# Last feed-forward of a two-layer gated transformer block: the first bias laid into the PSUM banks by single-row products, two squares on another engine, new orders

## The edit

1. The bias `b1` is no longer added by VectorE. VectorE inverts the token factor (`invert`), TensorE turns that column into a row on all partitions (`turn_factors`), ScalarE copies it to SBUF (`keep_factors`), and `add_bias` on TensorE lays `b1[n] / from_q` into the bank by a product with one row of contraction, row 32*n for block n. `first_product` then accumulates onto it, and GELU reads the bank with `scale=from_q`.
2. The squares of blocks 1 and 3 of tile 1 are taken by VectorE (`square_half`); the other six stay on ScalarE.
3. The lists of calls are reordered on TensorE, ScalarE, VectorE and GpSimd, in this stage and in those before it; some `keep_clock`, `keep_warm` and `keep_started` calls change number and place. Nine late weight pieces (`w11`, `w12`, `d0`, `w13`, `w20`, `d2`, `d3`, `w22`, `w23`) go to other `raw` buffers, and `set_unseen` waits for `h_done` instead of `silu_done`.

The diff, with the reorders of the earlier stages left out:

```diff
@@ -268,12 +268,16 @@
     xq = sb(stay, "xq", [P, D], BF16, **far)
     xqt = sb(stay, "xqt", [P, DC, P], BF16, **far)
     junk1 = sb(stay, "junk1", [P, D], BF16, **far)
+    squares = sb(stay, "squares", [P, D], BF16, **far)
     NS = 4
+    SQUARED = [(0, n) for n in range(NS)] + [(1, 0), (1, 2)]
     am = sb(stay, "am", [P, TT, NS], **far)
     sq1 = [sb(stay, f"sq1_{i}", [P, TT, NS], **far) for i in range(2)]
     am1, sq_sum, vf, rinv, amn, ramn, to_q, from_q = (
         [sb(stay, f"{n}{i}", [P, TT], **far) for i in range(2)]
         for n in ("am1", "sq_sum", "vf", "rinv", "amn", "ramn", "to_q", "from_q"))
+    per_from_q = sb(stay, "per_from_q", [P, TT], **far)
+    row_from_q = [sb(stay, f"row_from_q{t}", [P, P], **far) for t in range(TT)]
 
 
     B = [stay.enter_context(nc.psum_tensor(f"bank{i}", [P, 512], F32)) for i in range(8)]
@@ -283,6 +287,7 @@
     S1, PT1, O1, W = B[0:3], B[4:6], B[6:8], B[7]
     XT, HQT, Y1 = B[6:8], B[4:6], B[6:8]
     H = [[B[3], B[6], B[3], B[6]], B[0:4]]
+    RQ = [B[3][:, 0:P], B[0][:, 0:P]]
 
 
     units = [(g, qb) for g in range(HKV) for qb in range(TT)]
...
@@ -938,18 +947,31 @@
                 last = pe.transpose(bf(XT[t])[:, k * P:(k + 1) * P], xq[:, k * P:(k + 1) * P], ident_bf[:])
             last.then_inc(XT_full, 1)
 
+        def turn_factors(t):
+
+            pe.wait_ge(per_done, t + 1)
+            if t == 1:
+                pe.wait_ge(exp1_done, 2 * 2 * E1)
+            pe.transpose(RQ[t], per_from_q[:, t:t + 1].to_broadcast([P, P]), ident[:]).then_inc(RQ_full, 1)
+
+        def add_bias(t, blocks_of_h):
+
+            pe.wait_ge(row_done, t + 1)
+            pe.wait_ge(late_arrived, 2 * 16)
+            if t == 0:
+                pe.wait_ge(*((gelu_done, 2) if blocks_of_h[0] == 2 else (xqt_done, 1)))
+            if t == 1:
+                pe.wait_ge(gelu_done, NS)
+            for n in blocks_of_h:
+                pe.matmul(H[t][n][:], row_from_q[t][32 * n:32 * n + 1, :], b1[32 * n:32 * n + 1, n * 512:(n + 1) * 512],
+                          start=True, stop=False)
+
         def first_product(t, n):
             if n == 0:
                 pe.wait_ge(xqt_done, t + 1)
                 pe.wait_ge(w_first, len(ORDER))
-            if t == 1 and n < 3:
-                pe.wait_ge(exp1_done, 2 * 2 * E1)
-            if t == 0 and n >= 2:
-                pe.wait_ge(hb_done, n - 1)
-            if t == 1 and n == 3:
-                pe.wait_ge(hb_done, NS)
             for k in range(DC):
-                last = pe.matmul(H[t][n][:], xqt[:, k, :], w1t[:, k, n * 512:(n + 1) * 512], start=k == 0, stop=k == DC - 1)
+                last = pe.matmul(H[t][n][:], xqt[:, k, :], w1t[:, k, n * 512:(n + 1) * 512], start=False, stop=k == DC - 1)
             last.then_inc(H_full, 1)
 
         def keep_warm():
...
+        values1(0)
+        keep_clock(1, B[3])
         turn_l1(1)
         scores1(3)
         turn_probs1(4)
+        keep_clock(1, B[3])
         turn_probs1(5)
         values1(1)
-        keep_clock(1, B[3])
         scores1(4)
         turn_probs1(6)
+        keep_clock(1, B[3])
         turn_probs1(7)
+        sum_values()
         values1(2)
         values1(3)
-        keep_clock(1, B[3])
         scores1(5)
         keep_clock(1, B[3])
         turn_probs1(8)
+        keep_clock(1, B[3])
+        scores1(6)
+        turn_probs1(9)
+        turn_probs1(10)
         turn_outputs(0)
-        turn_probs1(9)
-        sum_values()
-        scores1(6)
         keep_clock(1, B[3])
-        turn_probs1(10)
+        values1(4)
         turn_probs1(11)
-        values1(4)
         scores1(7)
         turn_probs1(12)
         turn_probs1(13)
+        keep_clock(1, B[3])
         values1(5)
         turn_probs1(14)
-        turn_xq(0)
         turn_probs1(15)
         values1(6)
+        turn_xq(0)
+        turn_factors(0)
         values1(7)
+        add_bias(0, (0, 1))
         first_product(0, 0)
         turn_outputs(1)
         first_product(0, 1)
+        add_bias(0, (2, 3))
         first_product(0, 2)
-        keep_clock(11, PT1[0])
+        keep_clock(0, PT1[0])
         first_product(0, 3)
+        turn_factors(1)
         turn_xq(1)
+        add_bias(1, (0, 1, 2, 3))
         first_product(1, 0)
         first_product(1, 1)
         first_product(1, 2)
         first_product(1, 3)
-        keep_clock(12, PT1[0])
-        keep_clock(4, Y1[1])
+        keep_clock(4, PT1[0])
+        keep_clock(5, Y1[1])
         turn_hq(0, 0)
         turn_hq(0, 1)
-        keep_clock(6, Y1[1])
+        keep_clock(1, Y1[1])
         second_product(0, 0)
         second_product(0, 1)
         turn_hq(1, 0)
...
@@ -1336,15 +1366,19 @@
             after(act, H_full, NS * t)
             act.activation(xqt[:].rearrange("p k q -> p (k q)"), XT[t][:].bitcast(BF16)[:, 0:D], ACT.Copy).then_inc(xqt_done, 1)
 
+        def keep_factors(t):
+            act.wait_ge(RQ_full, t + 1)
+            act.activation(row_from_q[t][:], RQ[t], ACT.Copy).then_inc(row_done, 1)
+
         def gelu(t, n):
-            own = hf[t][:, n * 512:(n + 1) * 512]
-            act.wait_ge(hb_done, NS * t + n + 1)
-            act.activation(own, own, ACT.Gelu).then_inc(gelu_done, 1)
+            act.wait_ge(per_done, t + 1)
+            act.wait_ge(H_full, NS * t + n + 1)
+            act.activation(hf[t][:, n * 512:(n + 1) * 512], H[t][n][:], ACT.Gelu, scale=from_q[0][:, t:t + 1]).then_inc(gelu_done, 1)
 
         def square_h(t, n):
             act.wait_ge(gelu_done, NS * t + n + 1)
             act.wait_ge(fx_sq, TT)
-            after(act, h_sq, NS * t + n)
+            after(act, h_sq, SQUARED.index((t, n)))
             act.activation(junk1[:], hf[t][:, n * 512:(n + 1) * 512], ACT.Square,
                            accum_out=sq1[1][:, t, n:n + 1]).then_inc(h_sq, 1)
 
...
-        keep_probs1(15)
         keep_outputs1(1)
         gelu(0, 0)
+        gelu(0, 1)
         square_x(1)
-        gelu(0, 1)
         square_h(0, 0)
+        square_h(0, 1)
         gelu(0, 2)
+        square_h(0, 2)
+        keep_factors(1)
+        gelu(0, 3)
         keep_xq(1)
-        square_h(0, 1)
-        gelu(0, 3)
-        square_h(0, 2)
         square_h(0, 3)
         gelu(1, 0)
+        gelu(1, 1)
         square_h(1, 0)
-        gelu(1, 1)
         gelu(1, 2)
         gelu(1, 3)
-        square_h(1, 1)
+        keep_hq(0, 0)
         square_h(1, 2)
-        keep_hq(0, 0)
-        square_h(1, 3)
         keep_hq(0, 1)
         scale_h()
         keep_hq(1, 0)
...
@@ -1810,20 +1844,25 @@
             after(dve, XT_full, t)
             dve.tensor_scalar(xq[:], xs[:], -MAGIC, 127.0, ALU.add, ALU.min).then_inc(xq_done, 1)
 
-        def add_bias(t, n):
-            dve.wait_ge(H_full, NS * t + n + 1)
-            dve.scalar_tensor_tensor(out=hf[t][:, n * 512:(n + 1) * 512], in0=H[t][n][:], scalar=from_q[0][:, t:t + 1],
-                                     in1=b1[:, n * 512:(n + 1) * 512], op0=ALU.mult, op1=ALU.add).then_inc(hb_done, 1)
+        def invert(t):
+            dve.reciprocal(per_from_q[:, t:t + 1], from_q[0][:, t:t + 1]).then_inc(per_done, 1)
 
         def largest(t, n):
             dve.wait_ge(gelu_done, NS * t + n + 1)
             own.done(dve.tensor_reduce(am[:, t, n:n + 1], hf[t][:, n * 512:(n + 1) * 512], AX_X, ALU.max,
                                        apply_absolute_value=True))
 
+        def square_half(t, n):
+            dve.wait_ge(gelu_done, NS * t + n + 1)
+            own.settle()
+            part = hf[t][:, n * 512:(n + 1) * 512]
+            own.done(dve.scalar_tensor_tensor(out=squares[:], in0=part, scalar=1.0, in1=part, op0=ALU.mult, op1=ALU.mult,
+                                              accum_out=sq1[1][:, t, n:n + 1]))
+
         def measure_h(t):
             own.settle()
             own.done(dve.tensor_reduce(am1[1][:, t:t + 1], am[:, t, :], AX_X, ALU.max))
-            dve.wait_ge(h_sq, NS * (t + 1))
+            dve.wait_ge(h_sq, NS if t == 0 else len(SQUARED))
             own.done(dve.tensor_reduce(sq_sum[1][:, t:t + 1], sq1[1][:, t, :], AX_X, ALU.add))
             own.settle()
             dve.tensor_scalar(vf[1][:, t:t + 1], sq_sum[1][:, t:t + 1], 1.0 / INNER, EPS_RMS, ALU.mult,
...
         add_heads(0, x_unseen[:])
         largest_x(0)
+        maximum1(14)
         variance_x(0)
-        maximum1(14)
         maximum1(15)
         quantise_x(0)
+        scale_b2()
+        invert(0)
         gains_last()
-        add_bias(0, 0)
         add_heads(1, x_even[:, 1, :])
         largest_x(1)
         variance_x(1)
-        add_bias(0, 1)
-        add_bias(0, 2)
+        largest(0, 0)
         quantise_x(1)
-        largest(0, 0)
-        add_bias(0, 3)
+        invert(1)
         largest(0, 1)
         largest(0, 2)
-        add_bias(1, 0)
         largest(0, 3)
         measure_h(0)
-        add_bias(1, 1)
-        add_bias(1, 2)
         scale_steps(0)
         largest(1, 0)
-        add_bias(1, 3)
+        largest(1, 1)
+        square_half(1, 1)
```

(145 more changed lines are left out.)

12 lines of the change are left out of this document (4 added, 8 removed).

## The program it belongs to

```python
x = x + tanh(g_xattn[0]) * L0_xattn(layernorm(x), ctx)   # 16 query heads, 4 KV heads of 128, rope, causal + context
x = x + tanh(g_ffn[0]) * L0_ffn(layernorm(x))            # silu(x@w_gate)*(x@w_up), 2-of-4 kept, @w_down, inner 2048
x = x + tanh(g_xattn[1]) * L1_xattn(layernorm(x), ctx)   # 16 heads of 32, causal, 256 keys
x = x + tanh(g_ffn[1]) * L1_ffn(layernorm(x))

def simple_rms_norm(x, dim):
    rms = sqrt(mean(x * x, -1) + EPS_RMS)
    return x / rms * dim ** (-0.5)
def activation_quant(x):
    scale = 127.0 / clip(max(abs(x), -1), EPS_Q)
    return clip(round(x * scale), -128, 127) / scale
def weight_quant(w):
    return sign(w) * mean(abs(w))
def bit_linear(x, w, b, dim_in):
    return activation_quant(simple_rms_norm(x, dim_in)) @ weight_quant(w).T + b
h = gelu(bit_linear(x, w1, b1, 512), approximate=False)  # 512 -> 2048   (L1_ffn)
return bit_linear(h, w2, b2, 2048)                       # 2048 -> 512
```

## The kernel as it stood

| | us |
|---|---|
| median of 3 runs (lowest, highest) | 299.86 (298.86, 300.32) |
| profiled execution, whole program | 301.57 |
| its span, slowest core (core 6); range of the cores | 299.8; 291.1 to 299.8 |
| mean granted TensorE clock of the cores, as a share of full speed | 0.942 (core 6) to 0.986 (core 0) |
| busy on core 6: TensorE, VectorE, ScalarE, GpSimd | 275.9, 199.3, 190.4, 145.4 |

### Its profile

How to read it: one execution, slowest core, us unless ns; L and a number is a source line. 1 busy time by engine, 2 the same in 40 slices (tenths; PEclk the granted TensorE clock), 3 DMA queues, 4 the chain that set the end, 5 groups by cost and what they waited for, 6 DMA issues and landing times. The chain is left out here.

```text
span 299.8 us, 4224 instructions; the slowest of 8 cores (291.1 to 299.8 us)
## 1 busy us (share of the span) xinstructions
PE 275.9 (92%) x1410; PEld 204.0 (68%) x1410; DVE 199.3 (66%) x430; ACT 190.4 (64%) x410; POOL 145.4 (48%) x143
## 2 busy tenths in 40 slices
PE   8889997999999999899979999999699899978994
PEld 3467885778878878676657888788478556653451
DVE  0679976578385575835655479679385665848972
ACT  2477845677577575766452564789696665866770
POOL 0036698998778679768520719480700000412300
PEclk9999889999999999999999889988979966979999
DMA  5989751613041331422089864998842220000001
GB/s 91 277 290 268 258 159 32 196 56 111 31 140 34 109 89 52 142 73 67 2 238 315 288 173 124 265 235 228 240 141 70 86 91 1 2 0 0 3 0 70
DMA packets 8581, 37.82 MB, mean 126 GB/s; under 512 B 1136, under 2 KB 2544, under 8 KB 4976
## 3 DMA queue, kind: packets, MB, share of 16 engines
q1 hardware_dynamic: 8560, 37.56, 42.8%
HBM read 37.03 MB, written 0.52 MB: 125 GB/s over the span
## 5 line engine op out<-in xcount | busy, mean ns | idle before, releaser
L396 POOL TENSOR_TENSOR w_lo<-raw,w_hi 128x512 fp32r<-128x512 f32 x50 | 66.4, 1339 | 22.7 <-ACT w_hi L1145 22.6
L133 PE MATMUL bank<-w_hi,nt_hi 128*128 128x512 f32 x112 | 47.1, 421 | 0.4 <-DVE w_lo L396 0.4
L135 PE MATMUL bank<-w_lo,nt_hi 128*128 128x512 f32 x112 | 46.0, 410 | 0.0
L134 PE MATMUL bank<-w_hi,nt_lo 128*128 128x512 f32 x112 | 46.0, 410 | 0.0
L1145 ACT ACTIVATE w_hi<-raw 128x2048 fp32r<-128x2048 f32 x14 | 26.9, 1919 | 6.2 <-PE bank L135 5.9
L133 PEld LDWEIGHTS bank<-w_hi,nt_hi 128*128 128x128 f32 x112 | 22.6, 202 | 5.5 <-issue 0.8
L1206 ACT ACTIVATE prob<-bank,nmax 128x384 f32<-128x384 f32 (+1 forms) x32 | 20.1, 632 | 9.7 <-DVE nmax L1577 9.7
L135 PEld LDWEIGHTS bank<-w_lo,nt_hi 128*128 128x128 f32 x112 | 22.6, 202 | 4.7
L495 POOL TENSOR_TENSOR rstd<-ve,minus_half 128x1 f32<-128x1 f32 x6 | 3.6, 594 | 45.4 <-DVE ve L1488 45.4
L134 PEld LDWEIGHTS bank<-w_hi,nt_lo 128*128 128x128 f32 x112 | 22.6, 202 | 4.2
L518 POOL TENSOR_SCALAR prob<-prob,rsum 128x384 f32<-128x384 f32 (+1 forms) x32 | 20.2, 640 | 4.8 <-DVE rsum L1582 4.7
(11 more groups left out here) (224 smaller groups left out, 717.2 us busy)
## 6 DMA issues: line engine op xcount, KB each, us to landing
raw<-in_weights SPq DMA_DIRECT2D x18, 1024.0 KB, 6.1
raw<-in_weights SPq DMA_DIRECT2D x8, 512.0 KB, 11.5
raw_late<-in_weights SPq DMA_DIRECT2D x4, 1024.0 KB, 6.6
raw_b<-in_weights SPq DMA_DIRECT2D x2, 1024.0 KB, 11.2
raw<-in_weights SPq DMA_DIRECT2D x4, 256.0 KB, 9.5
raw_d<-in_weights SPq DMA_DIRECT2D x1, 1024.0 KB, 9.8
raw_a<-in_weights SPq DMA_DIRECT2D x1, 1024.0 KB, 12.4
raw_c<-in_weights SPq DMA_DIRECT2D x1, 1024.0 KB, 18.0
```

Of the source, the lines that this page charges most:

```text
L133: pe.matmul(out, wh, xh, start=(start and k == 0), stop=False)
L134: pe.matmul(out, wl, xh, start=False, stop=False)
L135: last = pe.matmul(out, wh, xl, start=False, stop=(stop and k == len(terms) - 1))
L396: eng.tensor_tensor(lo_of(name)[:, own, :], raw4(name)[:, own, :], hi_of(name)[:, own, :].bitcast(F32), ALU.subtract).then_inc(w_second_po ...
```

## Measured

New time over old: 1.0261, so slower.

| | before | changed kernel | ratio, 95% interval |
|---|---|---|---|
| first measurement, median (lowest, highest) | 299.88 us (298.86, 300.32) | 307.56 us (306.95, 308.36) | 1.0261 (1.0197 to 1.0324) |
| second measurement, on another chip | 300.93 us (299.14, 314.39) | 301.83 us (298.49, 314.75) | 0.9999 (0.9965 to 1.0034) |

The first row is the result that the forecast is held against; it lies outside the range. The two rows can't be understood without one fact: in all five executions of the changed kernel recorded in the first measurement some cores ran at a lower mean clock (the lowest core means were 0.910 to 0.919; in the one that was profiled these cores stood at a granted clock of 0.81 for about a hundred microseconds), in the second measurement in one of twelve, and the ratio of the second row is taken over executions without that.

What follows compares the result with a forecast made beforehand. VectorE, almost without a gap from about 271 to 288 us in the last feed-forward, was taken to hold up ScalarE, with a fixed chain behind. 299.86 - 1.7 + 0.2 - 0.5 = about 297.9 us, range 293.5 to 301.5.

Steps and rivals of the forecast that it cites:

- the 1.7 us that it took off for earlier statistics of the second tile: Last feed-forward: walking the queues with known durations, the statistics of tile 1 are ready about 1.7 us earlier.
- its way to the slower side: Last stage: with 23 fillers gone the clock falls, final sixteen products take twice 3.63 us, end near 301.5 us; slower 0.18.
- 4.0 us of work from VectorE: Last feed-forward: eight bias instructions go (5.8 us), two squares (1.5 us) and two reciprocals (about 0.3 us) come; 4.0 us less.
- the wait for the GELUs of tile 0: Last feed-forward: bias products of tile 1 wait until all GELUs of tile 0 are through, as banks are shared; no separate size.
- The small term of the sum: Last feed-forward: the first `finish`, now ahead of the last quantisation, gives back about 0.2 us of the gain.
- The reorders ahead of the last attention: Stages before the last attention: the reorders outside the attention stage were taken as zero.
- The four bias products of a tile overlap: Last feed-forward, TensorE: a tile's four single-row products lie on different rows and overlap, about 1 us for the four.
- The two squares: Last feed-forward: two squares move from ScalarE to VectorE at about the same price each, 1.5 us; ScalarE gives up 1.2 us.
- the 0.5 us guessed: Attention stage: the reorders add a little gain through more fillers, guessed at 0.5 us.
- The clock of 0.79: Attention stage of the kernel before: the granted clock averaged 0.79, given with the gain expected from more fillers.

## Review

### Why the prediction was wrong

The forecast was 297.9 us, 2 us under the kernel before, in a range of 293.5 to 301.5 us; measured were 307.56 us, 2.6% over the kernel before. Two things failed. The forecast's sum had no term for a clock held low over a third of the kernel, which made the measured time; and the 1.7 us that it took off for earlier statistics of the second tile were not there even at full clock.

**Main cause of the measured time, left out of the sum: a granted clock held at 0.81.** The forecast started from the time of the kernel before, and so from its clock, and had a fall only in the last stage as its way to the slower side. In the profile after, the four cores of die 0 stood at 0.81 from about 206 us to the end and took 302.6 to 305.1 us. The cores of the other die, without the hold, had a median of 297.7 us. From the same point of the program (the third turn of hidden blocks in the first feed-forward) to the last product the slowest core took 104.6 us and core 4 of the other die, the fastest, 93.6 us. Measured again on another chip, the changed kernel was held in one execution of twelve and came to 0.9999 (0.9965 to 1.0034) of the kernel before, and the kernel before had such executions too, 8 of 22 and 2 of 23, at 312 to 315 us. With the last two stages of the change alone, two cores were held from before 20 us to about 170 us, ahead of anything that kernel changes. So the 2.6% is no price of the bias products, squares or orders by their work.

The Trainium skill, page "TensorE: Matmul & The Clock Gate", section "Seeing it yourself", tells of a peak-current limiter that takes a whole die to 13/16 of the clock when three of its cores run dense matmuls, and holds it while the load lasts. The value agrees with the 0.81 here. The whole die does not always go: with the last stages alone cores 0 and 1 were held while 2 and 3 of the same die had means of 0.970 and 0.976. Nor did it last as long as the load: that hold ended at about 175 us while TensorE was busy for 29.4 of the 30 us from 170 us on.

What decides whether an execution is held stays open. So does why the first measurement had it in five executions of the changed kernel and in none of five of the kernel before. On the second chip the share of held executions changed with the kernel (none of eleven with the last stages put back, five of six with the last stages alone) and with the measurement (22 of 58 executions in the first job there, 4 of 47 in the next). Both kept profiles of held executions from that chip show the hold from 20 to 170 us, not the one from 206 us to the end. So an effect of the new order on the late hold is neither shown nor excluded; no run tests it.

**The step that failed without the hold: the statistics of tile 1 coming 1.7 us earlier.** The forecast took 4.0 us of work from VectorE and carried 1.7 us of it to the statistics of tile 1. VectorE was relieved as counted, but the statistics came no earlier. Measured from the quantised tile 0 to the statistics of tile 1, on cores whose clock stayed at 1.00: 21.8 us before, 22.0 us after. In the second measurement the clock fell there on every core of the changed kernel, and it took 23.6 to 23.7 us on seven cores and 25.7 us on one. Two terms:

- *The second tile starts later.* At full clock VectorE quantised tile 1 9.9 us after tile 0 before, and 11.1 us in the changed kernel. Two delays make up that difference. VectorE gets the attention's result 5.6 instead of 5.0 us after quantising tile 0; on TensorE the first bias products (1.13 us) now stand ahead of the attention's last turn. Then VectorE waits 0.60 us for ScalarE's square of the tokens, which now stands behind two GELUs instead of one. The four bias products add 1.14 us behind that, after a wait for the last GELU of tile 0, which itself waits behind the copy of the inverted factor (TensorE idle 0.81 us). So the first products of tile 1 began 14.1 to 14.2 us after tile 0 was quantised, where they had begun after 11.5 us (12.6 us on the cores whose clock had fallen). The forecast named the wait for the GELUs of tile 0, gave it no price of its own, and did not name the two others. What VectorE saved behind that start only made up for it.
- *The clock fell over those products.* On core 3 of the changed kernel in the second measurement the granted clock averaged 0.77 from 276 to 280 us, and the sixteen products took 5.13 us instead of 3.63. Part of this stretch ran at the lower of the clock's two levels (1.2 instead of 2.4 GHz); before the fall, from 268 to 272 us at a clock of 1.00, TensorE had been busy for only 2.96 of 4 us, and from 272 to 276 us, where it began, for 3.00. With twelve fillers (products whose result nobody reads) put into the waits the clock read 1.00, the products took 3.63 us, and the kernel came to 0.9921 (0.9894 to 0.9949) of the kernel before. The forecast had the fall of the clock as its way to the slower side, but at the final sixteen products; those still took 3.63 us on core 4. The right mechanism was put at the wrong place and left out of the sum.

The small term of the sum, 0.2 us lost by the first `finish` going ahead, was not there either: from the statistics of tile 1 to the end took 11.8 us before and 11.7 us in the changed kernel.

**The reorders ahead of the last attention, taken as zero, hold a cost.** Together they came out level: with only these kept (last two stages as before) the ratio was 0.9984 (0.9946 to 1.0022). But in the first feed-forward VectorE's choice of the kept values now falls on top of GpSimd's weight pieces. The changed kernel, core 4, VectorE and then GpSimd:

```profile
188.14 0.29 DVE L1746 TENSOR_TENSOR score<-c 128x256 bf16<-128x256 bf16 x1
188.35 1.38 DVE L1747 TENSOR_TENSOR score<-c 128x256 bf16<-128x256 bf16 x1
189.66 1.51 DVE L1748 TENSOR_TENSOR score<-c 128x512 bf16<-128x512 bf16 x1
191.20 1.26 DVE L1750 TENSOR_TENSOR score<-score,c 128x256 bf16<-128x256 bf16 x1
192.38 1.35 DVE L1751 TENSOR_TENSOR score<-score,c 128x256 bf16<-128x256 bf16 x1
193.66 0.28 DVE L1752 TENSOR_TENSOR score<-c,score 128x256 bf16<-128x256 bf16 x1
```
```profile
188.28 5.30 POOL L402 TENSOR_TENSOR w_lo<-raw,w_hi 128x512 fp32r<-128x512 f32 x4 [2.27 <-ACT w_hi L1175]
```
Its TensorE, waiting for the chosen values:
```profile
195.60 0.66 PE L865 MATMUL bank<-ident,h 128*128 128x128 f32 x4 [3.48 <-DVE h L1737]
```

Four of the bf16 instructions, 0.28 to 0.42 us alone, take 1.26 to 1.51 us while GpSimd's four run, TensorE stops for 3.48 us, and from 196 to 202 us its granted clock averages 0.72. With the first feed-forward put back the ratio was 0.993 (0.9846 to 1.0014), and the cores with a mean clock of 0.955 or more took 295.7 us, against 296.5 us for the whole change. With the first attention put back they took 296.5 us, no difference. So the cost is at most about 0.8 us, an indication only, since the times overlap. The stop itself is plain in the rows, on all eight cores; but the kernel before had one of its own, of 1.5 to 3.6 us at 213 to 219 us, where four cores of this profile of the changed kernel have one of 1.8 to 2.4 us at 221 to 225 us. The Trainium skill, page "SBUF — State Buffer", section "SBUF: two separate sides", says that a VectorE instruction with two SBUF inputs and a GpSimd instruction that reads SBUF exclude each other for whole instructions; the trace agrees in that each of the four costs about 1 us more; GpSimd's own stay at 1.33 us.

**What was right.** The four bias products of a tile overlap: 1.14 us for four, as two take 1.13 us, where "about 1 us" had been assumed. The Trainium skill, page "TensorE: Matmul & The Clock Gate", section "Part 3: Packing small matmuls — row/col tiling", has products on different row groups running at once, and the trace agrees. The two squares cost 1.4 us on VectorE. The reordered attention gave more than the 0.5 us guessed: 26.8 us against 28.7 us from its first maximum to the quantised tile 0, medians of single profiles on two chips, and 30.2 us on the second chip with the last stages put back. The start of the stage moves as well, so this is an indication only. The clock of 0.79 that the forecast read there was that of the slowest core; core 0 of the same profile had 1.00 over the same 20 us.

### What to carry to other kernels

When work leaves a full engine, ask where its new route starts the next tile: here VectorE had 4 us less to do, and the next tile still began 2.7 us later at full clock, behind bias products, a square and a bank that GELU had to free. Each wait so opened on TensorE also needs its filler counted anew: twelve fillers in the right waits were worth 0.8%, where the whole change without them was worth nothing. Compare stretches at the same clock: a median over cores of which some had fallen to the lower level showed a gain of 1.2 us in one stage that no core at full clock had. And look at the clock of every core before explaining a time by the program: here two kernels that were level in the second measurement differed by 2.6% in the first.

### What the runs showed of the hardware

- A granted clock of 0.81 held for 100 to 158 us, over all cores of a die (from 206 us on, the profile after) or over pairs (from 16 to 17 us on, two profiles of the second measurement's chip), and for 4 to 19 us at a time on all cores in the profile of the kernel before. Counted from each core's own start, it began within about 0.3 us on the two cores of a pair (0 and 1, 2 and 3, 4 and 5, 6 and 7). On the second chip the slowest held core took 309 to 316 us in 23 of 26 such executions, while undisturbed cores averaged 296 to 297 us.
- Four f32 products with one row of contraction and 512 columns, on four different row groups, take 1.14 us together; two take 1.13 us.
- GELU with a scale per partition, read from PSUM, took 0.69 us for 128x512, and 0.62 us in place in SBUF without a scale.
- Bf16 instructions of VectorE on 128x256 with two SBUF inputs took 0.28 us alone and 1.26 to 1.38 us beside GpSimd's f32 instructions of two SBUF inputs.
